# Four whole-tile loads of x, and a new order of the small tasks around an attention loop

## The edit

Each of the four 128x1024 tiles of x is loaded by one transfer instead of two, and the statistics of a tile wait for the whole of it. The dummy products go from 4, 1 and 18 to 5, 3 and 15. In PROLOGUE the k projection comes ahead of q, and `fold` moves in from FILL; FILL now holds the projection k(1,0), and `lo` of k(0,1) and q(1,0) move into the loop. The lists of all eight units are written anew; units 2 and 6 are shown. Over the whole loop, the uninterrupted runs of float32 products (`values`, `den`, `shift`, `gT`, `pT`) are 39 before and 37 after. All products are the same in number and shape, but for the dummies.

```diff
--- before.py
+++ after.py
 LOOP = {
...
     2: [
-        (0, 'max', (3, 1, 0)), (1, 'recip', (0, 2)), (1, 'max', (3, 5, 0)), (2, 'values', 13), (2, 'values', 14),
-        (2, 'values', 15), (2, 'max', (3, 5, 1)), (3, 'max', (3, 3, 0)), (5, 'max', (3, 6, 1)),
-        (6, 'lo', ('q', (2, 0))), (6, 'acc', 1), (6, 'k', (2, 0)), (7, 'k', (2, 1)), (7, 'den', 1), (8, 'onorm', 0),
-        (8, 'values', 16), (8, 'values', 17), (8, 'lo', ('k', (2, 0))), (8, 'max', (3, 7, 0)), (10, 'q', (2, 1)),
-        (10, 'recip', (0, 3)), (10, 'max', (3, 7, 1)), (12, 'lo', ('q', (2, 1))), (13, 'values', 18),
-        (15, 'recip', (1, 0)), (15, 'v', (1, 0)), (17, 'lo', ('k', (2, 1))), (17, 'max', (4, 1, 0)),
-        (18, 'max', (4, 4, 1)), (19, 'shift', 3), (20, 'recip', (1, 1)), (20, 'values', 19), (20, 'values', 20),
-        (20, 'values', 21), (20, 'max', (4, 5, 0)), (20, 'max', (4, 0, 0)), (21, 'max', (4, 6, 0)),
-        (22, 'recip', (1, 2)), (22, 'max', (4, 4, 0)), (23, 'max', (4, 7, 0)),
+        (0, 'recip', (0, 2)), (1, 'max', (3, 5, 0)), (1, 'values', 10), (1, 'values', 11), (1, 'lo', ('q', (2, 0))),
+        (1, 'values', 12), (1, 'values', 13), (2, 'values', 14), (2, 'values', 15), (3, 'acc', 1),
+        (3, 'max', (3, 1, 0)), (5, 'max', (3, 1, 1)), (5, 'max', (3, 7, 0)), (5, 'k', (2, 0)), (5, 'max', (3, 6, 1)),
+        (7, 'k', (2, 1)), (7, 'lo', ('k', (2, 0))), (7, 'recip', (0, 3)), (8, 'max', (3, 7, 1)), (8, 'q', (2, 1)),
+        (9, 'lo', ('k', (2, 1))), (10, 'max', (4, 4, 0)), (12, 'den', 1), (12, 'shift', 3), (13, 'max', (4, 5, 0)),
+        (13, 'lo', ('q', (2, 1))), (15, 'recip', (1, 0)), (16, 'v', (1, 0)), (17, 'max', (4, 1, 0)), (17, 'onorm', 0),
+        (17, 'max', (4, 0, 1)), (19, 'recip', (1, 1)), (20, 'max', (4, 7, 0)), (20, 'values', 16), (20, 'values', 17),
+        (20, 'values', 18), (20, 'max', (4, 5, 1)), (22, 'max', (4, 4, 1)), (23, 'max', (4, 3, 1)),
     ],
...
     6: [
-        (0, 'max', (7, 6, 1)), (0, 'osplit', 4), (0, 'osplitlo', 4), (0, 'values', 46), (0, 'values', 47),
-        (1, 'philo', (0, 0)), (2, 'max', (7, 2, 0)), (2, 'out', (0, 0, 1)), (2, 'xlo', (0, 0)), (2, 'philo', (0, 1)),
-        (2, 'acc', 5), (3, 'max', (7, 0, 0)), (4, 'xhi', (0, 1)), (5, 'max', (7, 6, 0)), (5, 'phi', (0, 1)),
-        (6, 'max', (7, 7, 0)), (7, 'max', (7, 2, 1)), (8, 'values', 48), (8, 'den', 5), (8, 'max', (7, 3, 0)),
-        (8, 'recip', (5, 0)), (9, 'g', (0, 0)), (9, 'xlo', (0, 1)), (10, 'onorm', 5), (10, 'recip', (5, 1)),
-        (11, 'max', (7, 3, 1)), (12, 'max', (7, 7, 1)), (15, 'recip', (5, 2)), (16, 'gpool', (0, 0)),
-        (17, 'osplit', 5), (17, 'values', 49), (17, 'values', 50), (18, 'recip', (5, 3)), (19, 'shift', 7),
-        (20, 'f', (0, 0)), (21, 'g', (0, 1)), (22, 'osplitlo', 5), (22, 'acc', 6), (23, 'gT', (0, 0)),
+        (0, 'osplitlo', 4), (1, 'max', (7, 6, 0)), (1, 'philo', (0, 0)), (1, 'phi', (0, 0)), (3, 'values', 45),
+        (3, 'out', (0, 0, 1)), (4, 'xlo', (0, 0)), (5, 'den', 5), (5, 'values', 46), (5, 'values', 47),
+        (6, 'max', (7, 1, 1)), (6, 'xhi', (0, 1)), (6, 'max', (7, 5, 0)), (7, 'acc', 5), (7, 'max', (7, 2, 0)),
+        (7, 'g', (0, 0)), (7, 'xlo', (0, 1)), (8, 'max', (7, 3, 1)), (8, 'max', (7, 0, 0)), (8, 'phi', (0, 1)),
+        (8, 'philo', (0, 1)), (8, 'recip', (5, 0)), (9, 'gpool', (0, 0)), (10, 'recip', (5, 1)),
+        (11, 'max', (7, 2, 1)), (11, 'recip', (5, 2)), (12, 'recip', (5, 3)), (13, 'onorm', 5), (13, 'values', 48),
+        (13, 'values', 49), (13, 'values', 50), (13, 'values', 51), (13, 'values', 52), (14, 'max', (7, 3, 0)),
+        (15, 'max', (7, 7, 1)), (19, 'shift', 7), (19, 'osplit', 5), (20, 'g', (0, 1)), (21, 'f', (0, 0)),
+        (22, 'acc', 6), (23, 'gT', (0, 0)), (23, 'gpool', (0, 1)),
     ],
...
 }
 PROLOGUE = [
-    ('stats', 0), ('bnvar', 0), ('warm', (0, 4)), ('whi', 'k'), ('stats', 1), ('warm', (1, 1)), ('gmean', 0),
-    ('wlo', 'k'), ('whi', 'q'), ('gain', 0), ('gvar', 0), ('norm', (0, 0)), ('norm', (0, 1)), ('warm', (2, 18)),
-    ('q', (0, 0)), ('normlo', (0, 0)), ('k', (0, 0)), ('wlo', 'q'), ('k', (0, 1)), ('whi', 'v'), ('stats', 2),
-    ('normlo', (0, 1)), ('stats', 3), ('gmean', 1), ('lo', ('k', (0, 0))), ('max', (0, 2, 0)), ('max', (0, 5, 0)),
-    ('gvar', 1), ('q', (0, 1)), ('lo', ('q', (0, 0))), ('max', (0, 2, 1)), ('max', (0, 3, 0)), ('v', (0, 1)),
-    ('max', (0, 1, 1)), ('max', (0, 0, 0)), ('max', (0, 1, 0)), ('max', (0, 6, 0)), ('max', (0, 3, 1)), ('table', 0),
-    ('max', (0, 5, 1)), ('whi', 'og'), ('v', (0, 0)), ('max', (0, 7, 0)), ('max', (0, 6, 1)), ('max', (0, 4, 1)),
-    ('max', (0, 0, 1)), ('max', (0, 4, 0)), ('max', (0, 7, 1)), ('v', (0, 2)), ('shift', 0), ('v', (0, 3)),
+    ('warm', (0, 5)), ('bnvar', 0), ('whi', 'q'), ('whi', 'k'), ('warm', (1, 3)), ('stats', 0), ('stats', 1),
+    ('gmean', 0), ('gvar', 0), ('wlo', 'k'), ('gain', 0), ('norm', (0, 0)), ('norm', (0, 1)), ('warm', (2, 15)),
+    ('k', (0, 0)), ('normlo', (0, 0)), ('q', (0, 0)), ('k', (0, 1)), ('wlo', 'q'), ('normlo', (0, 1)), ('stats', 2),
+    ('stats', 3), ('whi', 'v'), ('lo', ('k', (0, 0))), ('fold', 0), ('gmean', 1), ('max', (0, 5, 0)),
+    ('max', (0, 6, 0)), ('q', (0, 1)), ('gvar', 1), ('max', (0, 3, 0)), ('max', (0, 6, 1)), ('max', (0, 0, 0)),
+    ('lo', ('q', (0, 0))), ('v', (0, 1)), ('max', (0, 3, 1)), ('max', (0, 2, 1)), ('max', (0, 1, 0)),
+    ('max', (0, 4, 1)), ('max', (0, 1, 1)), ('whi', 'og'), ('v', (0, 0)), ('max', (0, 0, 1)), ('table', 0),
+    ('max', (0, 4, 0)), ('max', (0, 5, 1)), ('max', (0, 2, 0)), ('max', (0, 7, 0)), ('max', (0, 7, 1)), ('v', (0, 2)),
+    ('shift', 0), ('v', (0, 3)),
 ]
 FILL = [
-    ('lo', ('k', (0, 1))), ('lo', ('q', (0, 1))), ('q', (1, 0)), ('gain', 1), ('fold', 0), ('lo', ('q', (1, 0))),
+    ('gain', 1), ('q', (1, 0)), ('k', (1, 0)), ('lo', ('q', (0, 1))),
 ]
 TAIL = [
-    ('recip', (7, 0)), ('recip', (7, 1)), ('recip', (7, 2)), ('recip', (7, 3)), ('g', (1, 0)), ('onorm', 7),
-    ('osplit', 7), ('gpool', (1, 0)), ('osplitlo', 7), ('y', (0, 0)), ('xhi', (1, 1)), ('out', (1, 0, 1)),
-    ('out', (1, 1, 1)), ('gT', (1, 0)), ('phi', (1, 1)), ('y', (0, 1)), ('philo', (1, 1)), ('w', (0, 0, 0)),
-    ('xlo', (1, 1)), ('w', (0, 1, 0)), ('f', (1, 0)), ('f', (1, 1)), ('probs', (1, 0)), ('f', (1, 2)),
-    ('w', (0, 0, 1)), ('probs', (1, 1)), ('f', (1, 3)), ('probs', (1, 2)), ('w', (0, 1, 1)), ('pT', (1, 0, 0)),
-    ('pT', (1, 1, 0)), ('g', (1, 1)), ('probs', (1, 3)), ('pT', (1, 0, 1)), ('pT', (1, 1, 1)), ('gT', (1, 1)),
-    ('xbn', (1, 0)), ('y', (1, 0)), ('gpool', (1, 1)), ('y', (1, 1)), ('w', (1, 0, 0)), ('w', (1, 1, 0)),
-    ('xbn', (1, 1)), ('w', (1, 0, 1)), ('w', (1, 1, 1)),
+    ('recip', (7, 0)), ('osplit', 7), ('recip', (7, 1)), ('recip', (7, 2)), ('g', (1, 0)), ('y', (0, 0)),
+    ('recip', (7, 3)), ('onorm', 7), ('gpool', (1, 0)), ('osplitlo', 7), ('out', (1, 1, 1)), ('out', (1, 0, 1)),
+    ('phi', (1, 1)), ('philo', (1, 1)), ('w', (0, 0, 0)), ('xhi', (1, 1)), ('y', (0, 1)), ('w', (0, 1, 0)),
+    ('gT', (1, 0)), ('xlo', (1, 1)), ('f', (1, 0)), ('f', (1, 1)), ('w', (0, 0, 1)), ('probs', (1, 0)), ('f', (1, 2)),
+    ('probs', (1, 1)), ('f', (1, 3)), ('probs', (1, 2)), ('w', (0, 1, 1)), ('pT', (1, 0, 0)), ('pT', (1, 1, 0)),
+    ('g', (1, 1)), ('pT', (1, 0, 1)), ('pT', (1, 1, 1)), ('probs', (1, 3)), ('gpool', (1, 1)), ('gT', (1, 1)),
+    ('y', (1, 0)), ('xbn', (1, 0)), ('y', (1, 1)), ('w', (1, 0, 0)), ('w', (1, 1, 0)), ('w', (1, 0, 1)),
+    ('xbn', (1, 1)), ('w', (1, 1, 1)),
 ]
...
-        x_loaded = {(i, n): sem(f"x_loaded{i}{n}") for i in range(B * CC) for n in range(NH)}
+        x_loaded = [sem(f"x_loaded{i}") for i in range(B * CC)]
...
             for b in range(B):
                 for i in range(CC * b, CC * b + CC):
-                    for n in range(NH):
-                        sp.dma_start(xs[:, i, cols(n)], x[i][:, cols(n)]).then_inc(x_loaded[i, n], 16)
+                    sp.dma_start(xs[:, i, :], x[i]).then_inc(x_loaded[i], 16)
                 sp.dma_start(wraw[:, :, W_LOAD[b]], w_all[:, :, W_LOAD[b]]).then_inc(w_loaded[b], 16)
             sp.dma_start(ww[:], ww_all).then_inc(ww_loaded, 16)
...
                 if kind == "stats":
 
-                    dve.wait_ge(x_loaded[arg, 0], 16)
+                    dve.wait_ge(x_loaded[arg], 16)
                     nc.vector.bn_stats(stats[:, arg, 0, :], xs[:, arg, 0:HALF])
-                    dve.wait_ge(x_loaded[arg, 1], 16)
                     link(nc.vector.bn_stats(stats[:, arg, 1, :], xs[:, arg, HALF:N]))
                     nc.vector.bn_aggr(mv[:, arg, :], stats[:, arg, :, :].rearrange("p a s -> p (a s)")).then_inc(
                         channel_stats, 1)
```

More of the change, by code:

```diff
@@ L66 @@
     0: [
[L67 to L75, removed]
-    ],
-    1: [
[L78 to L85, removed]
-    ],
@@ L98 @@
-    3: [
[L99 to L105, removed]
-    ],
@@ L107 @@
-    4: [
[L108 to L117, removed]
-    ],
@@ L119 @@
-    5: [
[L120 to L130, removed]
-    ],
@@ L142 @@
-    7: [
```

(68 more changed lines are left out.)

## The program it belongs to

```python
# x: (2, 256, 32, 32) float32, n = 1024 positions, 4 heads of 64 channels
h_ = group_norm(x, gn_scale, gn_bias)                    # 32 groups
q, k, v = (conv1x1(h_, w, b).reshape(b, HEADS, hc, n) for (w, b) in ...)
scores = jnp.einsum('bhcn,bhcm->bhnm', q, k) * c ** -0.5
attn = jax.nn.softmax(scores, axis=-1)
out = jnp.einsum('bhnm,bhcm->bhcn', attn, v)
x = x + conv1x1(out, wo, bo)

g_x = maxpool2(conv1x1(x, g_w, g_b))                     # 128 channels, 256 positions
f = jnp.einsum('bnc,bck->bnk', theta(x), maxpool2(x))
y = jnp.einsum('bnk,bko->bno', softmax(f), g_x)
return batch_norm(conv1x1(y, W_w, W_b)) + x
```

## Where the time went without the edit

| | before |
|---|---|
| median of 3 runs | 276.15 us (275.81 to 276.46) |
| profiled execution | 275.45 us, span 273.7 us |
| PE busy | 261.5 us (96%) |
| DVE busy | 181.3 us (66%) |
| POOL busy | 178.4 us (65%) |
| ACT busy | 147.2 us (54%) |
| PE's share of the chain that ended last | 90% |

### Its profile

One profiled execution on the slowest core, in us unless ns is written; L12 is line 12 of the kernel. 1 busy time (PEld: TensorE's weight loads), 2 busy tenths in 40 slices (PEclk: granted clock), 3 DMA queues, 4 the chain that ended last, 5 costly groups with the idle time before them and its releaser, 6 DMA issues.

```text
span 273.7 us, 3607 instructions
## 1 busy us (share of the span) xinstructions
PE 261.5 (96%) x1178; PEld 163.4 (60%) x1178; DVE 181.3 (66%) x307; ACT 147.2 (54%) x226; POOL 178.4 (65%) x103
## 2 busy tenths in 40 slices
PE   3799999999999999999999999999999999979995
PEld 3785685656456655558644555665666665536861
DVE  3779789978397748765638956776882160475934
ACT  2547236446846574345636547333845689733472
POOL 8201823867989769864935989998899998910000
PEclk9999799999999999999999999999999999999999
DMA  6805001121000031000013001000000000000314
GB/s 215 284 18 139 0 1 38 31 61 26 1 3 20 20 79 39 0 0 4 9 30 77 2 15 24 0 4 1 0 0 3 0 0 2 0 0 2 112 44 153
DMA packets 5201, 9.97 MB, mean 36 GB/s; under 512 B 896, under 2 KB 1088, under 8 KB 5184
## 3 DMA queue, kind: packets, MB, share of 16 engines
q1 hardware_dynamic: 5040, 9.74, 12.6%
q10 hardware_dynamic: 144, 0.01, 0.0%
HBM read 3.42 MB, written 2.10 MB: 20 GB/s over the span
## 4 chain that ended last, share of the span: by engine, by line
PE 90%; DVE 6%; DMA 1%; issue 1%; ACT 0%; SPq 0%
PE ps L1088 22%; PE ps L1072 12%; PE ps L991 11%; PE ps L1073 10%; PE ps L925 8%; PE ps L926 7%; PE ps L927 7%; DVE mx L809 4%; PE ps L1002 3%; PE ps L1049 3%; PE ps L1055 3%; PE ps L936 2%; DMA xs<-x 1%; PE ps L1043 1%; DVE q L802 1%
## 5 line engine op out<-in xcount | busy, mean ns | idle before, releaser
L498 POOL TENSOR_TENSOR esum<-esum,ex 128x1024 f32<-128x1024 f32 x47 | 112.2, 2387 | 18.2 <-ACT ex L691 14.3
L809 DVE TENSOR_REDUCE mx<-ps 128x1 f32<-128x512 f32 x128 | 82.8, 682 | 36.8 <-PE ps L991 35.6
L691 ACT ACTIVATE ex<-ps 128x1024 f32<-128x1024 f32 x64 | 65.2, 1023 | 50.4 <-PE ps L1073 50.0
L1088 PE MATMUL ps<-ex,vt 128*64 128x512 f32 x256 | 61.9, 604 | 0.0
L1072 PE MATMUL ps<-qhh,khl 128*128 128x512 f32 x128 | 52.5, 411 | 0.0
L1073 PE MATMUL ps<-q,k 128*128 128x512 f32 x128 | 50.2, 392 | 0.0
L991 PE MATMUL ps<-khl,qhh 128*128 128x512 f32 (+1 forms) x128 | 48.4, 420 | 0.8 <-DVE mx L809 0.2
L991 PEld LDWEIGHTS ps<-khl,qhh 128*128 128x128 f32 (+1 forms) x128 | 23.3, 187 | 20.6 <-DVE mx L809 8.8
L1072 PEld LDWEIGHTS ps<-qhh,khl 128*128 128x128 f32 x128 | 24.0, 188 | 17.2 <-issue 9.9
L1088 PEld LDWEIGHTS ps<-ex,vt 128*64 128x64 f32 x256 | 15.9, 136 | 29.5 <-issue 26.8
L824 DVE RECIPROCAL rden<-rden 128x128 f32<-128x128 f32 x32 | 28.9, 929 | 5.5 <-ACT rden L611 5.2
(11 more groups left out here) (137 smaller groups left out, 373.4 us busy)
## 6 DMA issues: line engine op xcount, KB each, us to landing
xs<-x SPq DMA_DIRECT2D x8, 256.0 KB, 5.3
qhh<-qhh SPq DMA_DIRECT2D x16, 128.0 KB, 2.3
k<-khl SPq DMA_DIRECT2D x8, 256.0 KB, 3.6
out<-xs SPq DMA_DIRECT2D x8, 256.0 KB, 2.0
wraw<-w_all SPq DMA_DIRECT2D x1, 640.0 KB, 8.0
wraw<-w_all SPq DMA_DIRECT2D x1, 512.0 KB, 6.0
q<-stage SPq DMA_DIRECT2D x16, 2.0 KB
ww<-ww_all SPq DMA_DIRECT2D x1, 128.0 KB, 7.7
```

Source lines behind the costliest of these rows:

```text
L498: nc.gpsimd.tensor_tensor(e, a, ex[:, g % EXP_BUFS, :], ALU.add).then_inc(summed, 1)
L691: nc.scalar.activation(ex[:, g % EXP_BUFS, :], flat[:, cols(g % 2, 2 * HALF)], ACT.Exp, scale=SCALE).then_inc(exp_done, 1)
L809: nc.vector.tensor_reduce(mx[:, u % 2, j, n:n + 1], w, axis=AX.X, op=ALU.max).then_inc(freed["dve"], 1)
L1088: last = nc.tensor.matmul(ps[half(h), ACC, :], vt[:, p // 2, t, c:c + HC], ex[:, g % EXP_BUFS, cols(h)], start=(t == 0), stop=(t == TILES ...
```

## Expected

TensorE was taken to bound the kernel from about 16 us to the end, behind one chain from x to the first projection. Terms 1.1 - 0.5 + 0.5 + 0.8 = 1.9 us took 276.15 to 274.3 us, range 272.2 to 276.5.

## Measured

The edit saved 1.3% of the run time.

| | before | after |
|---|---|---|
| median | 275.92 us (6 runs, 273.63 to 276.46) | 272.19 us (6 runs, 271.03 to 272.93) |
| profiled execution, span | 275.45, 273.7 us | 271.03, 269.3 us |
| PE busy | 261.5 us | 258.5 us |
| DVE busy | 181.3 us | 182.6 us |

The changed kernel is faster by 3.7 us: the ratio is 0.987, with a 95% interval of 0.983 to 0.991. The forecast was 274.3 us (276.15 less 1.9), and the measured time stands at the lower edge of its range.

A forecast was written before the change was run, and what follows sets the result against it.

The forecast's parts named there:

- The forecast sum: Whole kernel: 1.1 - 0.5 + 0.5 + 0.8 = 1.9 us less; faster by over 0.2% had a chance of 0.72.
- The slow stretch: Prologue: TensorE's granted clock falls to 0.50 for three microseconds; 0.5 us counted on from this and TensorE's idle times together.
- the gaps: Prologue, 20 to 36 us: TensorE idles while sixteen score tiles wait for VectorE's maxima; shares 0.5 us with the low clock.
- Three fewer dummies: Ahead of the first projection: 18 dummies take 6.65 us, 0.37 each; three fewer give 1.1 us, operands being there.
- Whole tiles of x: Start of kernel: first statistics wait for all of a tile instead of half, which gives 0.5 us back.
- k first: Prologue: VectorE can split k in its idle 1.49 us before 20.20 us; part of the 0.5 us.
- Fewer uninterrupted runs of float32 products (39 to 37): Loop: a run of float32 products costs 0.4 us, so two fewer give 0.8 us.
- the feared waits of 0.3 us at several places: Loop: maxima in new places not taken in time; with a longer slow clock 3 us together, 277.2 us; slower: chance 0.13.
- The tail keeps its work: Tail, behind the loop: its work stays the same, and no gain was counted there.

## Review

### Why the prediction was right in direction and short in size

The forecast was 1.9 us less, and 3.7 us were measured. Where TensorE's granted clock stays at its upper level, the new schedule gives 1.4 us by the run times. The rest is a slow stretch of that clock, which by their times five of the six compared executions of the kernel before had to pay for, and none of the changed kernel's. In the traced execution of before the clock stood at 0.50, the lower of its two levels (1.2 GHz), from 28 to 31 us, where a v projection stands between score tiles that VectorE needs for its maxima. Its twelve products took 2.9 us, from here to the next score tile:

```profile
28.45 0.58 PE L925 MATMUL ps<-wh,hh 128*128 128x256 f32 x1
...
31.30 2.38 PE L991 MATMUL ps<-khl,qhh 64*128 64x512 f32 x6
```

In the changed kernel, at a clock of 1.00, the same twelve took 1.6 us (27.42 to 29.00).

**The forecast sum, 1.9 us.** With 12 runs of the changed kernel and 31 of the kernel before side by side on another chip, the change gave 1.85 us (274.41 to 272.56, ratio 0.992, 0.989 to 0.996). At a mean granted clock of 1.000 it was 1.4 us (273.98 to 272.54). The first comparison gave twice as much, since five of its six runs of before took 275.45 us or more. In the two largest samples of the kernel before, on two other chips, all runs that long had a mean clock of 0.993 or 0.994, and they were 6 of 29 and 11 of 31. That the five all had the slow stretch is inferred from their times; the clock of one is on record, 0.994.

**The slow stretch** was seen, and only the gaps and it together were put at 0.5 us. That is the step that was mis-sized. Runs of before at the mean clock that goes with it, 0.994, took 275.86 us, runs at 1.000 took 273.98, so it costs 1.9 us. Two traces of the changed order confirm the mechanism. With their first projection at the same time, one at a clock of 1.00 and one with the stretch from 22 to 26 us, they had spans of 271.0 and 272.6 us. The longest single wait of VectorE for a score tile was 0.8 us in one and 2.3 us in the other.

**That the change could make the stretch harmless** is a step that the forecast did not have; it priced the dummies by their length alone. Ahead of the group means the kernel before has five dummies, the changed kernel eight. With five, in either kernel, all 37 runs at a mean clock of 0.992 to 0.994 were over 1 us slower than the median of the same kernel's runs at 0.998 and up. With eight it was 6 of 28, and three traces show why: the stretch lies at 9 to 14 us, where it hits only dummies. Two pairs of kernels differ by the early dummies alone. In the kernel before, going from five to eight took it from 29 of 29 to 3 of 6; in the changed kernel, going back to five gave 4 of 4, while two of twelve runs of the changed kernel itself were hit and took 274.2 us. Eight dummies are no guarantee (the kernel before with eight still had the stretch at 29 to 33 us in its trace, and its median was no better), and what brings the stretch to an execution at all stays open.

**Three fewer dummies, 1.1 us forecast.** The mechanism holds: with 18 dummies again in the changed kernel, first projection, first score and end all came 0.7 us later in the trace. The size missed, because a dummy has no fixed price. The forecast took 6.65 us for 18 (and read the start of the first projection off their end, 15.9 us, where it is 15.67), but the same 15 took 5.26 us in one execution and 6.41 in another, at a granted clock of 1.00 in both. In the second one the first projection started at 15.66 us, no earlier than in the kernel before. By run times the 0.7 us can't be told from nothing.

**Whole tiles of x, 0.5 us given back.** This step failed. The statistics wait for the small vectors, for which VectorE waits ahead of its first task: the row that the forecast read names them at 4.04 us, and in the changed kernel they come at 4.28. Then VectorE works through four half tiles without a gap. With half-tile loads put back the group means started at 7.42 us instead of 7.35, and the time, 271.74 us, could not be told from that of the changed kernel.

**k first, part of 0.5 us.** VectorE's idle 1.49 us ahead of the second image's means did shrink, to 0.21. Nothing of it reached the end. From the first projection to the first score it took 24.2 us in two traces of the changed kernel, and 22.8 without k(1,0), a projection of the second pair of heads that the change moved there from the loop. Before took 24.4 with the stretch, which the 1.9 us of the run times bring to an estimated 22.5. No trace of before without the stretch was obtained, so this zero is an estimate. Moving `fold`, twelve small products on the vectors of constants, ahead of the maxima gave nothing either: with it back, the maxima were ready 1.0 us sooner and the first score started at the same time, 38.23 against 38.28 us.

**Fewer uninterrupted runs of float32 products (39 to 37), 0.8 us.** The size came within 0.2 us, the count behind it does not hold. From the first score to the first product of the tail it was 201.94 us before and 199.94 after, 1.38 of it the moved k(1,0), and 0.6 saved. With only loads and prologue changed the loop took 200.7 us, so the new loop saved 0.75 there. A step of `values` (exponentials times v) costs 0.86 us in any length of run, and starting a run 0.15. But the 39 and 37 runs that were counted include transposes, and these show no such price in the chain of before:

```profile
228.16 0.44 PE ps L1043 x4
228.59 0.23 PE ps L1072
```

Four transposes take 0.44 us, and the score product behind them its usual 0.23. Of `values` and `den` (the sum of the exponentials) alone there are 33 uninterrupted runs before and 30 after. Three fewer at an estimated 0.35 to 0.4 us each make 1.05 to 1.2 us, and the new loop has two waits of 0.2 us for VectorE that the old one lacks. That would leave what was measured; but no kernel changed the number of runs alone, so that the switches are what was saved is argued, not shown. Of the feared waits of 0.3 us at several places only these two came.

**"The tail keeps its work" was true, "so no gain" was not.** From its first product to the end the tail went from 31.7 to 31.1 us. Before, TensorE stood idle for 0.6 us ahead of the output projection of the attention. The chain of before names what ended last:

```profile
245.41 0.61 ACT yv L670
```

By the program this projection does not need that copy. It waits for the low part of the attention output, made by VectorE. Here are the two instructions, before and after:

```profile
245.09 0.69 DVE L836 TENSOR_TENSOR hl<-o,hh 128x512 fp32r<-128x512 f32 x1
246.04 0.47 PE L925 MATMUL ps<-hh,wh 128*128 128x512 f32 x1 [0.68 <-ACT yv L670]
```

```profile
240.71 0.69 DVE L834 TENSOR_TENSOR hl<-o,hh 128x512 fp32r<-128x512 f32 x1
241.66 0.47 PE L923 MATMUL ps<-hh,wh 128*128 128x512 f32 x1
```

In both the projection starts 0.26 us behind the end of the low part. But in the kernel before TensorE had nothing to do from 245.37 us on, while in the changed one it is busy until 241.55. The low part comes 0.6 us earlier in the tail, mainly since the `den` of the last unit, with which its chain begins, stands ahead of three steps' `values` at the end of the loop and no longer of two. The wait of 0.6 us is in all four traces with the old loop and tail, and in none of the seven with the new ones.

Added up for the two first traces, 4.4 us apart: 1.6 us up to the first projection (by estimate 0.7 for the three dummies, 0.7 since all of them sped up sooner, 0.2 since they began sooner), 1.6 from there to the first score (the slow stretch), 0.6 in the loop, 0.6 in the tail. Where the dummies do not speed up sooner, loop and tail are left, 1.2 us, near the 1.4 us of the run times at a full clock. That 0.6 in the loop, 0.6 in the tail and 0.7 for the dummies also make 1.9 us, the number forecast, is luck: the forecast had it out of other terms (1.1, -0.5, 0.5, 0.8).

### What to carry to other kernels

Before a gain near 1% is explained, look at the runs of both kernels sorted by mean granted clock, and run them side by side on one chip: here the first comparison showed 3.7 us, and a larger one on another chip half of that. Cut the traces at marking instructions (first projection, first score, first product of the tail); the pieces behind the first score repeated within 0.2 us while the times of single runs differed by 3 us. Look also at how many runs of each kernel pay for a low clock, and not only at how often it is low: here three more dummy products near the start went with most of the slow stretches costing nothing. Where the profile names what ended a wait, check in the program that the waiting instruction needs it. A `values` or `den` product among float32r ones may be worth grouping, at an estimated 0.35 to 0.4 us for each run that goes; no run here tested that by itself.

### What the runs showed of the hardware

- A stretch of 3 to 4 us at a granted clock of 0.50 comes in some executions of the same program and not in others: 18 of 60 runs of the kernel before in the two largest samples had the mean clock of 0.993 or 0.994 that goes with it. It costs 1.6 to 1.9 us where TensorE feeds the critical path. Among dummies no loss shows: the 15 dummies took 5.22 us with the stretch in them and 5.26 without, in two kernels whose prologues are the same:

```profile
9.09 5.22 PE L935 MATMUL ps<-ident,group 128*128 128x128 f32 x30
```

- The dummies speed up while they run, at a moment that varies: single records took 421 ns at first and 275 ns later. This is not in the granted clock, which reads 1.00 for both in the trace of before. By the Trainium skill, page "TensorE: Matmul & The Clock Gate", section "What's actually happening", TensorE begins at half its clock, and the same kernel has a different number of slow products in different runs. The 5.26 and 6.41 us of the same 15 dummies agree with that.
- The first `values` or `den` product (float32) behind float32r ones costs 0.15 us extra, and the first float32r product behind it 0.43 to 0.50 instead of 0.23 us, in the chains of before and of after alike. Float32 transposes (0.11 us each) show neither between score products.
- Whether a slow stretch costs anything can hang on a few early products: with five dummies in the first microseconds all 37 runs at a mean clock of 0.992 to 0.994 were slow ones, with eight 6 of 28.
